# Five rotating row buffers in pruning and four in attention, in a four-layer graph kernel

## The edit

Pruning gets five row buffers in rotation (the three slots, the `spare` buffer, and the buffer of `query_twice`, which attention alone reads), attention four (the three slots and the `spare` buffer). Attention therefore leaves four blocks instead of three to pruning, whose order of blocks is changed to begin with those. SyncE issues block n's store as soon as it is pruned, and right behind it the load of block n + 5 (before: n + 3). The first three chunks of the gather stage are issued after blocks 28, 29 and 31. The loops of SyncE and VectorE in both stages are written out.

```diff
--- before.py
+++ after.py
@@ -822,7 +822,7 @@
         SL3 = 3
         CHUNK = 2 * BANK
         NC = N // CHUNK
-        held = [stream[:, s, :] for s in range(3)]
+        held = [*(stream[:, s, :] for s in range(3)), spare_block, q2[:, :]]
         prod = [stream[:, 3 + s, :] for s in range(3)]
 
         def score_products(pe, t, scores_ready, chunk_used, stationary, operands):
@@ -890,7 +890,8 @@
 
 
             with phase(f"i{it}_attend") as (block, sem):
-                loaded = [sem(f"block_loaded{s}") for s in range(SL3)]
+                HELD = 4
+                loaded = [sem(f"block_loaded{s}") for s in range(HELD)]
                 scores_ready, chunk_used, max_ready = sem("scores_ready"), sem("chunk_used"), sem("max_ready")
                 seen = sem("scores_seen")
                 exp_done, rz_ready, summed = sem("exp_done"), sem("rz_ready"), sem("block_summed")
@@ -910,11 +911,9 @@
 
                 @block.sync
                 def _(sp):
-                    def body(t):
-                        if t.k >= R:
-                            sp.wait_ge(chunk_used, t.n * NC - (SL3 - 1) * NC)
-                            sp.dma_start(held[t.k % SL3], adj_b[t.block]).then_inc(loaded[t.k % SL3], 16)
-                    row_blocks(sp, 3, LEAD, body, seq)
+                    for n in range(R, NB):
+                        wait(sp, chunk_used, (n - (HELD - 1)) * NC)
+                        sp.dma_start(held[n % HELD], adj_b[seq[n]]).then_inc(loaded[n % HELD], 16)
 
                 @block.tensor
                 def _(pe):
@@ -945,11 +944,12 @@
 
                     def body(t):
                         if t.k >= R:
-                            dve.wait_ge(loaded[t.k % SL3], 16 * (t.turn(SL3, R) + 1))
+                            dve.wait_ge(loaded[t.k % HELD], 16 * (t.turn(HELD, R) + 1))
                         wait(dve, summed, t.n - 2)
-                        weighted_scores(dve, t, held[t.k % SL3], seen, scores_ready, chunk_used, max_ready,
+                        weighted_scores(dve, t, held[t.k % HELD], seen, scores_ready, chunk_used, max_ready,
                                         (lambda: reciprocal(t.back(1))) if t.k >= 1 else None)
-                    row_blocks(dve, 3, LEAD, body, seq)
+                    for n in range(NB):
+                        body(last_step(n, seq))
                     reciprocal(last_step(NB - 1, seq))
 
                 @block.scalar
@@ -1008,15 +1008,16 @@
                         v.tensor_tensor(bank_of(edgeT, k), bank_of(fold4b, k), bank_of(accT, k), ALU.mult)\
                             .then_inc(masked, 1)
 
-                loaded = [sem(f"block_loaded{s}") for s in range(SL3)]
+                HELD = 5
+                loaded = [sem(f"block_loaded{s}") for s in range(HELD)]
                 stored = [sem(f"block_stored{s}") for s in range(SL3)]
                 scores_ready, chunk_used, max_ready = sem("scores_ready"), sem("chunk_used"), sem("max_ready")
                 seen = sem("scores_seen")
                 exp_done, cut_ready, pruned = sem("exp_done"), sem("cut_ready"), sem("pruned")
 
 
-                seq = [23, 24, 25, 26, 27, 28, 29, 30, 31, *range(23)]
-                R, LEAD = 3, 11
+                seq = [*range(22, NB), *range(22)]
+                R, LEAD = 4, 11
 
                 summed, rows_ready, deg_ready, inverse_ready, copies_ready, copies_taken = (
                     sem(n) for n in ("block_summed", "edge_sums_taken", "edge_sums_ready", "edge_inverse_ready",
@@ -1043,32 +1044,10 @@
                     return (n + 8) % NB
 
                 def buffer(t):
-                    if t.k < R:
-                        return held[(t.k + 2) % SL3]
-                    return spare_block if t.k == R else held[(t.k + 1) % SL3]
+                    return held[t.k % HELD]
 
                 @block.sync
                 def _(sp):
-                    def store(t):
-                        s = t.k % SL3
-                        sp.wait_ge(pruned, t.n + 1)
-                        sp.dma_start(Hp[t.block], prod[s]).then_inc(stored[s], 16)
-
-                    def load(t):
-                        sp.dma_start(buffer(t), adj_b[t.block]).then_inc(loaded[t.k % SL3], 16)
-
-                    def body(t):
-
-
-                        if t.k >= SL3:
-                            store(t.back(SL3))
-                        if t.k in (3, 4, 5):
-                            load(Step(t.n + 1, t.k + 1, None, 3, seq))
-                        if t.k >= 7:
-                            load(t)
-                    load(Step(3, 3, None, 3, seq))
-                    row_blocks(sp, 3, LEAD + 3, body, seq)
-
                     def load_chunk(x):
                         g, c = divmod(x, CH)
                         rows_c = slice(first_row(c), first_row(c) + 8)
@@ -1076,21 +1055,29 @@
                                      Hp[rows_c].rearrange("n p j -> p n j")[:, :, BANK * g:BANK * g + BANK])\
                             .then_inc(chunk_loaded[x % 3], 16)
 
-                    for s in range(SL3):
-                        sp.wait_ge(stored[s], 16 * 3)
-                    load_chunk(0)
-                    store(last_step(NB - 3, seq))
-                    for s, n in enumerate((6, 6, 5)):
-                        sp.wait_ge(stored[s], 16 * n)
+                    def wait_stored(blocks):
+                        for s in range(SL3):
+                            sp.wait_ge(stored[s], 16 * len(range(s, blocks, SL3)))
+
+                    def load(n):
+                        sp.dma_start(held[n % HELD], adj_b[seq[n]]).then_inc(loaded[n % HELD], 16)
+
+                    load(R)
+                    for n in range(NB):
+                        sp.wait_ge(pruned, n + 1)
+                        sp.dma_start(Hp[seq[n]], prod[n % SL3]).then_inc(stored[n % SL3], 16)
+                        if n + HELD < NB:
+                            load(n + HELD)
+                        if n == 28:
+                            wait_stored(10)
+                            load_chunk(0)
+                        if n == 29:
+                            wait_stored(18)
+                            load_chunk(1)
+                    wait_stored(26)
                     sp.wait_ge(scores_ready, NB * NC)
-                    load_chunk(1)
-                    store(last_step(NB - 2, seq))
-                    for s, n in enumerate((9, 8, 8)):
-                        sp.wait_ge(stored[s], 16 * n)
                     load_chunk(2)
-                    store(last_step(NB - 1, seq))
-                    for s in range(SL3):
-                        sp.wait_ge(stored[s], 16 * len(range(s, NB, SL3)))
+                    wait_stored(NB)
                     for x in range(3, groups * CH):
                         sp.wait_ge(gathered, x - 2)
                         sp.wait_ge(turned, x - 2)
@@ -1216,7 +1203,7 @@
                     def body(t):
                         s = t.k % SL3
                         if t.k >= R:
-                            dve.wait_ge(loaded[s], 16 * (t.turn(SL3, R) + 1))
+                            dve.wait_ge(loaded[t.k % HELD], 16 * (t.turn(HELD, R) + 1))
                         wait(dve, stored[s], t.turn(SL3) * 16)
                         wait(dve, summed, t.n - 2)
                         weighted_scores(dve, t, buffer(t), seen, scores_ready, chunk_used, max_ready)
```

## What the kernel has to compute

```python
att = Q @ edge_feat.T * scale * H              # attention: H is adj
att_scores = softmax(att, axis=1).mean(axis=0)
comp_scores = softmax(0.5 * structural + 0.5 * att_scores)
comp_mask = comp_scores >= th_comp
x_comp = x * comp_mask[:, None]
cos = xn @ xn.T                                # pruning: xn is x_comp, normalised
edge_scores = softmax(cos * H / TAU, axis=1)
H_pruned = H * ((edge_scores >= th_edge) & comp_mask[:, None])
connectivity = H_pruned.sum(axis=1)
...                                            # node mask from connectivity
agg = H_pruned.T * dv_isqrt[None, :] @ transformed
msg = dv_isqrt[:, None] * (H_pruned @ (agg * de_inv[:, None]))
x = relu(msg @ Theta)
```

## Where the time went without the edit

| | |
|---|---|
| time, median of 3 | 2545.32 us (2545.17 to 2545.76) |
| profiled execution | 2542.96 us, its span 2541.2 us |
| busy share of the span: PE, DVE, ACT | 81%, 70%, 31% |
| the main DMA queue (q1), share of 16 engines | 82.6%, 833.68 MB |
| L873, score products, DVE | 594.4 us busy, 132.4 us idle before, 90.3 of it until a row block's DMA |
| L1211, pruning pass, DVE | 278.0 us busy, 4484 ns each |
| L1279, transposes of the gather stage, DVE | 97.6 us busy for those from `spare`; 84.4 us idle before them |

### Its profile

How to read it: one execution, slowest core, us unless ns; L and a number is a source line. 1 busy time by engine, 2 the same in 40 slices (tenths; PEclk the granted TensorE clock), 3 DMA queues, 4 the chain that set the end, 5 groups by cost and what they waited for, 6 DMA issues and landing times. The chain is left out here.

```text
span 2541.2 us, 37390 instructions
## 1 busy us (share of the span) xinstructions
PE 2064.3 (81%) x15632; PEld 728.4 (29%) x15632; DVE 1772.7 (70%) x2037; ACT 784.8 (31%) x992; POOL 4.1 (0%) x16
## 2 busy tenths in 40 slices
PE   6788869799966666589999989977656669996898
PEld 2223233223221111133344323221111123333333
DVE  7875964088778888865544148869888875554898
ACT  0001011066633233311111026643323221111797
POOL 0000000000000000000000000000000000000000
PEclk9999989999978787789999999988878779998999
DMA  9967979989759989977769979948989896774696
GB/s 385 423 288 293 428 319 424 403 310 381 269 227 364 375 356 365 385 281 280 280 233 387 428 298 377 378 152 357 368 363 363 356 363 253 280 280 178 263 420 260
DMA packets 123763, 838.27 MB, mean 330 GB/s; under 512 B 8544, under 2 KB 10592, under 8 KB 76640
## 3 DMA queue, kind: packets, MB, share of 16 engines
q1 hardware_dynamic: 121424, 833.68, 82.6%
q10 hardware_dynamic: 2192, 2.40, 0.3%
HBM read 699.73 MB, written 136.31 MB: 329 GB/s over the span
## 5 line engine op out<-in xcount | busy, mean ns | idle before, releaser
L873 DVE CUSTOM_DVE_ANT_0 stream<-ps,stream 128x1024 f32<-128x1024 f32 x504 | 594.4, 1222 | 132.4 <-DMA stream<-in_adj 90.3
L884 ACT ACTIVATE stream<-stream,negmax 128x4096 f32<-128x4096 f32 x128 | 475.1, 3712 | 592.8 <-DVE negmax L878 592.8
L840 PE MATMUL ps<-edgeT,node_twice 64*128 64x512 f32 x1024 | 293.6, 697 | 248.2 <-DVE mx L873 248.2
L426 PE MATMUL ps<-stream,stage 128*64 128x512 f32 x1792 | 402.9, 600 | 55.6 <-DMA stream<-in_adjT 29.5
L1211 DVE SCALAR_TENSOR_TENSOR stream<-stream,cut 128x4096 f32<-128x4096 f32 x62 | 278.0, 4484 | 6.2
L840 PE MATMUL ps<-edgeT,query_twice 64*128 64x512 f32 x1024 | 246.8, 615 | 6.4 <-DVE edgeT L904 4.0
L1171 PE MATMUL ps<-stream,xw 32*64 32x512 f32 x4096 | 224.9, 589 | 2.4 <-issue 1.8
L840 PEld LDWEIGHTS ps<-edgeT,node_twice 64*128 64x128 f32 x1024 | 98.4, 209 | 438.8 <-DVE mx L873 323.2
L426 PEld LDWEIGHTS ps<-stream,stage 128*64 128x64 f32 x1792 | 126.8, 138 | 323.8 <-issue 250.5
L855 PE MATMUL ps<-stream,ones 128*1 128x512 f32 x1024 | 182.2, 849 | 11.2 <-DVE stream L1211 11.2
L1389 DVE SCALAR_TENSOR_TENSOR query_twice<-stream,query_twice 128x512 bf16<-128x512 f32 x256 | 154.6, 686 | 4.5 <-ACT query_twice L1367 4.5
(11 more groups left out here) (189 smaller groups left out, 1444.6 us busy)
## 6 DMA issues: line engine op xcount, KB each, us to landing
stream<-in_adj SPq DMA_DIRECT2D x178, 2048.0 KB, 11.7
stream<-in_adjT SPq DMA_DIRECT2D x74, 2048.0 KB, 13.1
pruned<-stream SPq DMA_DIRECT2D x64, 2048.0 KB, 7.5
spare<-pruned SPq DMA_DIRECT2D x22, 2048.0 KB, 11.0
query_twice<-pruned SPq DMA_DIRECT2D x22, 2048.0 KB, 11.3
node_twice<-pruned SPq DMA_DIRECT2D x20, 2048.0 KB, 11.5
query_twice<-in_adjT SPq DMA_DIRECT2D x7, 2048.0 KB, 34.8
node_twice<-in_adjT SPq DMA_DIRECT2D x7, 2048.0 KB, 34.8
```

The source lines that it names most:

```text
L426: last = nc.tensor.matmul(ps[F * h:F * h + F, bank + b, :], stage[:, t.k % SL, :], half_bank(src, b, h), start=False, stop=False, skip_gro ...
L840: last = nc.tensor.matmul(ps[:, 2 * slot + h, :], stationary[F * h:F * h + F, rows_n], bank_of(edgeT[F * h:F * h + F, :], c), start=True, ...
L873: nc.vector.tensor_tensor_reduce(out=prod[s][:, cols], in0=ps[:, 2 * slot:2 * slot + 2, :].rearrange("p a b -> p (a b)"), in1=block_in[:, ...
L884: nc.scalar.activation(prod[s], prod[s], ACT.Exp, bias=negmax[:, s:s + 1], accum_out=zsum[:, s:s + 1]).then_inc(exp_done, 1)
```

## Forecast, written ahead of the run

The prediction took DMA work, 10.6 us a block against VectorE's 9.6 us, as pruning's bound. Steady blocks (22 us), the spared load (5.3 us) and pruning's end made 30 us an iteration, 60 us in all: 2486 us, range 2466 to 2514 us.

## On the chip

Run time went down by 2.5%.

| | before | after |
|---|---|---|
| time, median | 2545.24 us (2542.63 to 2545.76) | 2480.86 us (2477.94 to 2481.99) |
| ratio of after to before | | 0.9747 (95% interval 0.973 to 0.9764) |
| span of the profiled execution | 2541.2 us | 2480.2 us |
| twenty steady blocks of pruning, first iteration | 227.9 us | 204.8 us |
| from the second store of pruning to the last, first and second iteration | 329.1, 331.7 us | 298.8, 296.9 us |

The kernel is 64.4 us faster. Pruning gives 30.3 us of it in the first iteration and 34.8 us in the second, together more than the difference of the two spans (61.0 us). Of the 4.1 us between them 2.2 us stand ahead of the first store (at 729.53 us of the span, 727.34 before); the rest was not followed. The gather stage gives nothing and takes nothing: VectorE's waits for its chunks are 65.2 us in all before and 64.4 us after.

What follows compares the result with a forecast made beforehand.

Steps and rivals of the forecast that it cites:

- The main cause: Pruning: VectorE waits 44.2 and 46.1 us for row-block loads issued only one block's work ahead of use.
- DMA work of 10.6 us a block: Steady pruning: a load and a store (4.19 MB) have a period of 11.4 us, DMA busy for 0.93 of it.
- VectorE's 9.6 us: Pruning: VectorE's time for a block that waits for nothing, from first product to its successor's store; faster than DMA work.
- 0.8 us a block: Steady pruning: idle DMA time a block, from loads issued too late; with five buffers the DMA engines stay near full.
- The spared load: Start of pruning: one more block on hand spares a load, 5.3 us in each iteration.
- The end of pruning: Last blocks of pruning: a gain since chunk loads no longer stand in front of a needed block; no separate size given.
- 30 us an iteration: Pruning: gain expected from steady blocks, the spared load and the end of pruning; twice 30 makes 60 us.
- 22 us of steady blocks: Pruning: 27 loads behind the starting stock, at 0.8 us each, give 22 us.
- 10 us of new waits: Gather stage: already waiting for a chunk at a DMA share of 0.94, it will wait some 10 us more.
- The prediction's way to a slower kernel, 2555 us: Pruning: deeper load queues delay stores, VectorE waits for three product slots, gather stage held up; slower by over 0.2%: 0.03.
- The written-out loops: Loops of SyncE and VectorE in attention and pruning: writing them out was said to cost little.

## Looking back

### Why the prediction came out right, and where a step of it was off

The time was forecast at 2486 us (2466 to 2514) and came out at 2480.86 us, 64.4 us faster where 60 us were forecast.

**The main cause.** In pruning a row block's load took 12.1 us to land and was issued 9.6 us ahead of its use, so VectorE waited 44.2 and 46.1 us for loads in the two iterations. With the change the load is issued three blocks ahead, and these waits are gone. With everything of the change kept but the loads issued as late as before, they came back (47.5 and 50.4 us) and the kernel took 2547.02 us, the time of the kernel before (ratio 1.0004, 0.9991 to 1.0016). The prediction named this cause, and the run bears it out. One block more of lead is enough: with four row buffers in pruning, two blocks ahead, the time was 2483.24 us.

**The step that failed: DMA work of 10.6 us a block.** In pruning of the kernel before a block took 11.4 us, with the DMA engines busy for a share of 0.93. The prediction took the product, 10.6 us, as the work that they need for a block's load and store, and as the bound once VectorE's 9.6 us a block no longer wait, so that only 0.8 us a block could come back. Twenty steady blocks took 227.9 us before and 204.8 us after, 1.16 us a block less and 10.24 us a block, under the supposed bound. And with four product slots beside four row buffers the same bytes went through at 9.65 us a block (429 GB/s in the window from 790 to 900 us). So share times period was no measure of work: 368 GB/s at a share of 0.93 would be 396 GB/s at a full one, and 415 and 429 GB/s were moved. The Trainium skill's page "DMA: Bandwidth & Descriptors", section "Specifications", has a fabric ceiling of 435 GB/s, by which an estimate for 4.19 MB is 9.6 us; the 9.65 us of that run agree with it. By the same section the HBM limit of one core is about 358 GB/s, and "HBM Reference" of the Trainium skill, section "Specifications (TRN2)", says that a core that streams alone goes well above it, to about 425 GB/s; the 429 GB/s measured here, reads and writes together, side with the latter.

VectorE's 9.6 us were read from the first product of one block to the store of the block before it, and not of its successor, as the prediction has it, since VectorE cuts a block only after the next one's products. That stretch holds one block's work all the same. With half of each load left out, where next to no wait was left, a block took 9.40 us.

**The spared load, 5.3 us an iteration: nothing.** The prediction let the block that attention hands over in addition save one load. With attention put back to three buffers and two loads at the start of pruning the time was 2481.91 us. The extra load ran in the 29 us ahead of the first pruned block, in which no other row block or product moved.

**The end of pruning: the gain came, but by another way.** The prediction's 30 us an iteration leave 2.7 us for it beside 22 us of steady blocks and 5.3 us for the spared load (12.7 us, if 10 us of new waits in the gather stage are already off, which it doesn't tell), and it let them come from chunk loads of the gather stage that no longer stand in front of a needed block. In the kernel before they stood in front of none: the first chunk's load was issued at 1044.70 us, behind that of the last row block at 1044.08 us. The last five blocks did take 6.3 and 6.7 us less in the two iterations (50.9 and 51.2 us before, 44.6 us each after). But with the new order of chunk loads kept and the row blocks loaded late they took 50.3 and 49.9 us, so most of that came with the lead of the loads again.

**The gather stage, 10 us of new waits an iteration: nothing.** From the node mask to the first copy after the stage it was 258.2 us before and 257.9 us after in the first iteration. The third chunk, issued at 1044.02 us, was first used at 1065.12 us without a wait.

**That the sum came out this close was in part luck.** The spared load counted 5.3 us an iteration and gave nothing. The steady blocks gave more than their term: 23.1 and 27.7 us over twenty blocks, where 0.8 us a block make 16 us. The two misses went in opposite ways.

**The other side: product slots.** The prediction's way to a slower kernel, 2555 us, was that more loads delay the stores, so that VectorE waits for one of the three product slots. The mechanism is real and its size was far smaller: 34.0 us of such waits in place of 90.3 us of waits for loads. A store landed in 10.5 us instead of 7.5 us, and its slot is wanted after one block's work. A fourth product slot (with ScalarE's loop written out and one chunk load moved, neither of which took part in a wait of the steady blocks) took 26.8 us off the kernel with four row buffers. With half of each load left out a store landed in 7.2 us, and these waits ended as well.

**The written-out loops** were said to cost little. Alone they gained 0.3% (ratio 0.9971, 0.996 to 0.9983).

### What to carry to other kernels

Compare for every buffer of a stream, loads and stores alike, the landing time under the traffic as it will be with the work that stands between issue and reuse. Here one block of work (9.6 us) was too little for a load of 12.1 us, two blocks were enough and three brought no more, and then one block was too little for a store of 10.5 us. When the loads came earlier here, the stores' landing time grew from 7.5 to 10.5 us, so the last spare buffer is best given to the side whose lead is now the shortest: as a fifth row buffer it brought nothing, as a fourth product slot 26.8 us.

### What the runs showed of the hardware that was not expected

A DMA share of 1.0 does not mean the highest rate. At a share of 1.01 the changed kernel moved 415 GB/s, and the one with four product slots 429 GB/s, over the same window with the same shapes; at 0.93 it had been 368 GB/s, which is 396 GB/s when scaled to a full share. By an estimate (the landing times of a load and a store together, over the time of a block) 1.7 transfers were outstanding on average before, 2.5 after and 3.5 with four product slots. Why a packet takes less time when more transfers are outstanding was not tried and stays open.

Landing times rose together: a store took 7.5 us before, 10.5 us after and 14.6 us with four product slots, a load in pruning 12.1, 15.6 and 19.0 us. The steps are 3.0 to 4.1 us, somewhat less than the 4.9 us that 2 MB take at 429 GB/s. This would fit transfers that share the same engines with others ahead of them; the order in which the engines serve them was not measured. The number of row buffers alone did not set these times: with four and with five of them, and three product slots, loads took 15.6 us and stores 10.8 and 10.5 us.
